# A ViT tower on one core: new written-out orders of the work on four engines, another order of the first loads, and dummy matmuls at other places

## The chip, the core and the metric

The kernel runs on one core of a Trainium2 chip. The metric is the time in microseconds of one execution on the device; the median of three runs is shown. The core has five engines that run their own instruction lists in order and wait for each other on semaphores: TensorE (PE, matmuls; PEld are its weight loads), VectorE (DVE), ScalarE (ACT), GpSimd (POOL) and SyncE (SP, which here only issues DMAs).

## The reference

16 images of 96 x 96 pixels become 36 tokens of 192 channels each (576 tokens), and pass two post-norm stages. Cut to what is computed:

```
h = conv_patches(x) + conv_b + pos                                  # 768 -> 192
h = layernorm(h + attn0(h))         # 12 heads, weights 1 + A + A*A/2, normalised
h = layernorm(h + ffn0(h))
    # ffn0: y = x + softmax attention of ln1(x);  y = y + mlp(y), 192 -> 768 -> 192, gelu
    #       xm = ln2(y);  y + sum over 4 experts of comb[e] * mlp_e(xm), two experts chosen per token
h = layernorm(h + attn2(h))         # one head of 192 channels, softmax
h = layernorm(h + ffn1(h))          # 12-head softmax attention, then an mlp;
    # the second half of the images sums three branches with fewer kept channels
```

## The kernel before

**Stages.** The 576 tokens are held as six tiles of 96 tokens; everything is done in two blocks `b` of three tiles (eight images). The work is cut into pieces, each named by a tuple, and each engine walks a list of pieces and runs its own part of each. In order of time the stages are: the patch convolution `("c", b)`; the 12-head attentions `a` = 0, 1; the mlp round `M` and the four expert rounds `E0` to `E3`; the single-head attention `a` = 2; the 12-head attention `a` = 3; the last mlp `F` with its two narrower branches `V1` and `V2`.

**Pieces.** `x` turns token-major tiles into channel-major ones on PE, and ACT and DVE then split the result into an upper and a lower part (a matmul in fp32 is done as several matmuls in a rounded format). `k`, `q`, `vt` are the projections (ten matmuls each); `v` the values of four images; `S`, `T`, `W` the scores, the transposed probabilities and the mix with the values of a pair of images (`E` is ACT's part between `S` and `T`); `O` turns the mixed heads and `p` projects them out. `h` is one third of a hidden layer (ten matmuls of 288 columns on each of two halves, gelu on ACT, then an upper part on ACT and a lower part, tile `hid_lo`, on DVE), and `s` the second layer of a round (54 matmuls of 192 columns). `gate`, `comb`, `ct` and `cb` choose the experts and add their biases. `s2`, `e2`, `t2`, `z2` are the single-head attention. `ws` and `qs` split a round's weights and an attention's projection weights: DVE rounds them to the upper part, POOL subtracts to get the lower part. `st`, `n`, `nh` are the statistics, the normalised tiles for the next matmuls and those for the residual sum.

**Keys.** In the 12-head attentions the scores need the keys spread by heads: for each of six heads a masked copy. DVE makes five of them (`keys`, L1187) and POOL one (L1452); `S` of a block's first pair waits for both.

**PSUM.** Two buffers `G0` and `G1` are used in turn by the pieces that empty a result at once; a piece claims the buffer that the piece two before it had, so it waits until that one is emptied (`claim`). A third buffer `R` holds scores, transposed probabilities and second layers.

**What sets the order.** One list `ORDER` is built by `_order()`; PE and POOL walk it, DVE walks it with some pieces moved (`_vector_order()`), ACT with one moved (`_scalar_order()`). SP issues its loads in the order of its code. The table `IDLE` puts dummy matmuls of 128 columns (80 of them, two matmul rows in the trace for each) ahead of pieces, on data that nothing uses.

**POOL's part in a normalisation.** DVE computes variances, POOL raises them to the power -0.5 (tile `rs`, L1461), DVE then normalises. POOL also adds up the residuals (tile `RB`, L1419).

```
            for piece in ORDER:
                kind, *at = piece
                if kind == "p" and at[0] in NORM_OF:
                    inverse_deviation(NORM_OF[at[0]], at[1])
                elif kind == "s" and tuple(at) in NORM_BEHIND:
                    inverse_deviation(NORM_BEHIND[tuple(at)], at[1])
...
                if piece in RESIDUAL_AT:
                    residual(*RESIDUAL_AT[piece])
```

So in POOL's list the pieces `("p", 3, b)` and `("s", "M", b)` stand for the power, and `("n", "n2", b)` and `("n", "ln2", b)` for the residual sum of the next stage.

## Time and profile before

| | us |
|---|---|
| median of 3 runs | 341.99 (341.43 to 342.80) |
| the profiled execution | 342.03 |
| its span, first to last instruction | 340.2 |
| mean granted TensorE clock, share of full | 0.951 |

The rows that follow come from the profiled execution. Its time and the median differ by 0.04 us. A share of busy time of PE counts dummies as well, and the clock is read beside it: a granted clock of 1.00 is 2.4 GHz, 0.50 is 1.2 GHz.

### The profile page before, as it was taken

To read this page: it belongs to the slowest core of one execution; us is meant where nothing else is said; L and a number is where in the kernel's file an instruction comes from. 1 tells how busy PE (TensorE), PEld (TensorE's weight loads), DVE (VectorE), ACT (ScalarE), POOL (GpSimd) and SP (SyncE) were. 2 spreads that over 40 slices of the span, in tenths; PEclk is the share of its full clock that TensorE was granted. 3 is DMA by queue.
4 is the path that set the end of the run, shared out by engine and by line. 5 is a ranking of instruction groups with operands and counts; after the bars stand their busy time and mean duration, and the time that the engine had idled before them with its cause. 6 is when DMAs were issued, how large, how long until landed. Compare 5 with 4: busy or idle time off the path is not lost.

```text
span 340.2 us, 6650 instructions
## 1 busy us (share of the span) xinstructions
PE 302.6 (89%) x2696; PEld 267.6 (79%) x2696; DVE 203.5 (60%) x448; ACT 150.5 (44%) x304; POOL 106.3 (31%) x72
## 2 busy tenths in 40 slices
PE   8688899897899988989899999998699897979992
PEld 6685768676688888979799998887568676869991
DVE  2552546787654568398444547466634769363884
ACT  2236636546485354174234534513423455704530
POOL 0081273414522233036842424321601403040011
PEclk9999999999999999999699999999955999997996
DMA  7950020120204002022211200110000000000001
GB/s 239 377 181 0 2 94 4 27 108 0 94 2 139 2 2 93 2 70 94 69 34 61 71 2 26 28 35 20 0 0 2 1 2 2 1 2 0 2 12 42
...
## 3 DMA queue, kind: packets, MB, share of 16 engines
...
## 4 chain that ended last, share of the span: by engine, by line
PE 61%; DVE 18%; ACT 8%; issue 7%; DMA 3%; POOL 3%; SPq 0%; POOLq 0%; DVEq 0%; ACTq 0%
PE G L636 6%; PE R L663 5%; PE R L545 5%; PE R L547 5%; PE R L546 5%; DVE keys L1187 5%; PE R L699 3%; DMA keys<-in_x 3%; PE G L552 3%; ACT hid_tmp L994 3%; DVE NRM L1121 3%; PE G L534 3%; PE G L647 2%; PE G L556 2%; PE G L553 2%
## 5 line engine op out<-in xcount | busy, mean ns | idle before, releaser
L994 ACT ACTIVATE hid_tmp<-G,hcols_sb 128x288 f32<-128x288 f32 x84 | 37.2, 495 | 65.4 <-PE G L556 57.7
L1467 POOL TENSOR_TENSOR w_parts<-raw_w,w_parts 128x1536 fp32r<-128x1536 f32 (+1 forms) x12 | 38.2, 3181 | 62.8 <-DVE w_parts L1241 62.8
L545 PE MATMUL R<-w_parts,hid_hi 128*96 128x192 f32 x216 | 55.3, 256 | 0.8 <-DVE hid_lo L1235 0.7
L547 PE MATMUL R<-w_parts,hid_lo 128*96 128x192 f32 x216 | 55.0, 255 | 0.0
L546 PE MATMUL R<-w_parts,hid_hi 128*96 128x192 f32 x216 | 55.0, 255 | 0.0
L1235 DVE TENSOR_TENSOR hid_lo<-hid_tmp,hid_hi 128x576 fp32r<-128x576 f32 x33 | 34.4, 1048 | 23.9 <-ACT hid_hi L1006 23.6
L1461 POOL TENSOR_TENSOR rs<-shifted_var,mhalf 96x3 f32<-96x3 f32 (+3 forms) x13 | 12.7, 977 | 92.1 <-DVE shifted_var L1101 92.1
L545 PEld LDWEIGHTS R<-w_parts,hid_hi 128*96 128x96 f32 x216 | 35.6, 165 | 1.1 <-issue 1.1
L546 PEld LDWEIGHTS R<-w_parts,hid_hi 128*96 128x96 f32 x216 | 35.6, 165 | 0.0
L547 PEld LDWEIGHTS R<-w_parts,hid_lo 128*96 128x96 f32 x216 | 35.5, 164 | 0.0
L663 PE MATMUL R<-keys,QT 96*36 96x216 f32 x192 | 25.0, 378 | 4.3 <-POOL keys L1452 2.8
L552 PE MATMUL G<-XT_hi,w_parts 128*128 128x288 f32 x72 | 23.5, 327 | 2.3 <-ACT hid_tmp L994 2.2
L699 PEld LDWEIGHTS R<-values,PT 108*36 108x36 f32 x384 | 15.9, 115 | 9.1 <-issue 8.1
L1006 ACT ACTIVATE hid_hi<-hid_tmp 128x576 fp32r<-128x576 f32 x33 | 22.6, 685 | 1.1
L1187 DVE TENSOR_SCALAR keys<-KT,const_sb 96x576 f32<-96x576 f32 x30 | 17.6, 651 | 8.7 <-ACT KT L937 7.3
L699 PE MATMUL R<-values,PT 108*36 108x51 f32 x384 | 18.8, 214 | 4.1 <-DVE O L1207 3.4
L1452 POOL TENSOR_SCALAR keys<-KT,const_sb 96x576 f32<-96x576 f32 x6 | 15.8, 2625 | 20.0 <-ACT KT L937 12.9
L553 PE MATMUL G<-XT_lo,w_parts 128*128 128x288 f32 x72 | 21.6, 301 | 0.0
L554 PE MATMUL G<-XT_hi,w_parts 128*128 128x288 f32 x72 | 21.6, 299 | 0.0
L555 PE MATMUL G<-XT_hi,w_parts 128*128 128x288 f32 x72 | 21.5, 299 | 0.0
L556 PE MATMUL G<-XT_hi,w_parts 128*128 128x288 f32 x72 | 21.5, 299 | 0.0
L534 PE MATMUL G<-const_sb 128*128 128x128 f32 x100 | 17.7, 309 | 2.8 <-DVE RB L1401 1.4
...
## 6 DMA issues: line engine op xcount, KB each, us to landing
...
brows_sb<-in_brows ACTq DMA_DIRECT2D x1, 675.5 KB, 12.1
...
```

The lines of the kernel that those rows point to most:

```text
L545: mm(o, w[0], m[0], start=start, stop=False)
L546: mm(o, w[0], m[1], start=False, stop=False)
L547: return mm(o, w[1], m[0], start=False, stop=stop)
L552: mm(o, wide[0], XH[:, 0, tokens], start=True, stop=False)
L553: mm(o, wide[0], XL[:, tokens], start=False, stop=False)
L556: return mm(o, rest[1], XH[:, 1, tokens], start=False, stop=True)
L663: last = mm(R[SECOND * s:SECOND * s + SEQ, n % 2, k * HHEADS * SEQ:(k + 1) * HHEADS * SEQ], QT[:, k, i * SEQ:(i + 1) * SEQ], KB[:, k, i, : ...
L699: last = mm(R[SECOND * s:SECOND * s + SEQ, 3, g * GW:(g + 1) * GW], PT[:, n % 2, g, SECOND * s:SECOND * s + SEQ], V[:, 2 * (b * BPAIRS + t ...
L994: out_of(turn, A(tmp[:, u, :], gbanks(turn, 128, BLOCK)[:, u, :], ACT.Gelu, bias=hcols_sb[:, bias, 2 * i + u:2 * i + u + 1]))
L1187: v.tensor_scalar(KB[:, :, b * IMAGES // 2:(b + 1) * IMAGES // 2, h, :], src, const_sb[0:HALF, HM_AT + h:HM_AT + h + 1], None, ALU.mult).t ...
L1235: v.tensor_tensor(lo, tmp, hi.bitcast(F32), ALU.subtract).then_inc(hid_lo, 1)
L1467: g.tensor_tensor(lo, raw[i][:], hi.bitcast(F32), ALU.subtract).then_inc(ws_lo, 1)
```

## The change

`ORDER` (PE), `VECTOR_ORDER`, `SCALAR_ORDER` and a new `POOL_ORDER` are written out as four lists. `IDLE` has other places and 77 dummies in place of 80. The first loads are cut and ordered otherwise: on SP's queue `qkv0` now goes ahead of the patches of block 1, and `brows` (675.5 KB) comes behind these; on ACT's queue the position table goes in halves, the constants in two parts (first the identity), and the convolution's bias by itself. The splitting of the patches of block 1 (`"cs"`) becomes a piece that stands behind `("x", 0, 0)`. `T` takes its dummies behind its wait, `W` behind the wait for the pair before it. No operation of the computation is added or taken away, except that the bias is added to the position table in two halves.

```diff
+ORDER = [
+    ("c", 0), ("x", 0, 0), ("k", 0, 0), ("q", 0, 0), ("vt", 0, 0), ("c", 1), ("S", 0, 0, 0), ("S", 0, 0, 1),
...
+VECTOR_ORDER = [
+    ("qs", 0), ("c", 0), ("x", 0, 0), ("cs",), ("k", 0, 0), ("c", 1), ("ws", 0, 0), ("x", 0, 1), ("qs", 1),
+    ("W", 0, 0, 0), ("W", 0, 0, 1), ("W", 0, 0, 2), ("W", 0, 0, 3), ("k", 0, 1), ("ws", 0, 1), ("p", 0, 0),
...
+POOL_ORDER = [
...
+    ("z2", 1), ("nh", "c", 1), ("k", 3, 1), ("n", "n2", 0), ("p", 3, 0), ("n", "n2", 1), ("p", 3, 1), ("s", "F", 0),
...
 IDLE = {
...
+    ("x", 0, 0): 2, ("k", 0, 0): 4, ("O", 0, 0): 4, ("v", 0, 1, 0): 1, ("T", 0, 1, 0): 2, ("T", 0, 1, 1): 2,
+    ("x", 1, 0): 1, ("v", 0, 1, 1): 1, ("W", 1, 0, 0): 5, ("W", 1, 0, 1): 1, ("vt", 1, 1): 3, ("O", 1, 0): 3,
+    ("O", 1, 1): 4, ("gate", 0): 1, ("t2", 0): 2, ("z2", 0): 4, ("k", 2, 1): 1, ("s2", 1): 1, ("k", 3, 0): 4,
+    ("z2", 1): 1, ("W", 3, 0, 0): 2, ("T", 3, 0, 2): 1, ("x", 6, 0): 7, ("T", 3, 1, 2): 1, ("W", 3, 1, 1): 4,
+    ("O", 3, 1): 4, ("s", "F", 0): 3, ("x", 6, 1): 2, ("h", "F", 1, 0): 4, ("h", "V1", 1, 0): 1, ("h", "V2", 1, 1): 1,
 }
...
             for t in range(BTILES):
                 load(f"x{t}", xp_sb[:, 0, t, :, :], x[:, 0, t, :, :])
+            load("qkv0", qkv_sb[0][:], qkv0)
             load(f"x{BTILES}", xp_sb[:, 1, :, :, :], x[:, 1, :, :, :])
-            load("qkv0", qkv_sb[0][:], qkv0)
+            load("pos1", pos_sb[:, bt(1), :], pos[:, bt(1), :])
+            load("brows", brows_sb[:], brows.partition_broadcast(128))
...
             def transpose_probs(a, b, t):
                 n = pair_no(a, b, t)
-                if ("T", a, b, t) in IDLE:
-                    pe.wait_ge(shifted, n)
-                    idle(("T", a, b, t), R[:, (n + 1) % 2, :])
                 if n >= 1:
                     pe.wait_ge(pt_ready, n)
+                    idle(("T", a, b, t), R[:, 2, :])
...
-            act.dma_start(pos_sb, pos).then_inc(loaded["pos"], 16)
-            act.dma_start(const_sb[:], const).then_inc(loaded["const"], 16)
-            act.dma_start(brows_sb[:], brows.partition_broadcast(128)).then_inc(loaded["brows"], 16)
+            act.dma_start(conv_b[:], brows[0:DIM].partition_broadcast(TILE)).then_inc(loaded["conv_b"], 16)
+            act.dma_start(pos_sb[:, bt(0), :], pos[:, bt(0), :]).then_inc(loaded["pos0"], 16)
+            act.dma_start(const_sb[:, 0:HM_AT], const[:, 0:HM_AT]).then_inc(loaded["ident"], 16)
             act.dma_start(cols_sb[:], cols).then_inc(loaded["cols"], 16)
+            act.dma_start(const_sb[:, HM_AT:], const[:, HM_AT:]).then_inc(loaded["const"], 16)
             act.dma_start(gcols_sb[:], gcols).then_inc(loaded["gcols"], 16)
...
+                elif kind == "cs":
+                    act.wait_ge(loaded[f"x{BTILES}"], 16)
+                    for t in range(BTILES):
+                        A(patch_parts[0][:, t, :, :], xp_sb[:, 1, t, :, :], ACT.Copy).then_inc(conv_hi, 1)
...
-            for piece in ORDER:
+            for piece in POOL_ORDER:
```

**PE, the first pieces.** PE's list of before from the end of the first block of patches (L572) to the first projection: the second block of patches (L545 to L547, 54 matmuls), then both `x` (L595, L596), then `k` (L552).

```order
L572 MATMUL G<-values,keys 96x192 [waits loaded_x2]
...
L545 MATMUL G<-w_parts,hid_hi 96x192 [waits conv_lo,conv_hi,loaded_x3]
...
L595 MATMUL G<-const_sb,H 128x96 [waits turn_emptied_0,loaded_const]
...
L595 MATMUL G<-const_sb,H 128x96 [waits turn_emptied_1,loaded_const]
...
L552 MATMUL G<-XT_hi,hid_hi 96x288 [waits x_lo,qkv_hi,x_hi,qkv_lo]
...
L663 MATMUL R<-keys,QT 36x216 [waits keys_spread_pool,pad_set,keys_spread_dve,turn_emptied_1]
```

The same place in the changed kernel, where the lines are L548 (first block), L572 and L573 (`x`), L527 (`k`), L520 (second block) and L640 (`S`); L509 are dummies.

```order
L548 MATMUL G<-values,keys 96x192 [waits loaded_x2]
...
L509 MATMUL G<-const_sb 128x128 [waits loaded_ident]
...
L572 MATMUL G<-const_sb,H 128x96 [waits turn_emptied_0]
...
L527 MATMUL G<-XT_hi,hid_hi 96x288 [waits qkv_hi,x_lo,qkv_lo,x_hi]
...
L520 MATMUL G<-w_parts,hid_hi 96x192 [waits conv_hi,conv_lo,loaded_x3,turn_emptied_1]
...
L640 MATMUL R<-keys,QT 36x216 [waits keys_spread_pool,pad_set,keys_spread_dve,turn_emptied_1]
```

The second block of patches has moved from ahead of the first `x` to between the projections and the first `S`, and only the first block's `x` stands ahead of `k`.

**PE, the expert biases.** Before, between rounds `E0` and `E1`: the transposed expert weights (`ct`, L792), a piece of `h` (L552 and on), dummies (L534), the biases of block 0 (`cb`, L803), a piece of `h`, a dummy and the biases of block 1.

```order
L792 MATMUL G<-const_sb,comb 4x96 [waits turn_emptied_1,comb_ready]
...
L552 MATMUL G<-XT_hi,w_parts 128x288 [waits x_hi,w_lo,x_lo,w_hi,turn_emptied_0]
...
L534 MATMUL G<-const_sb 128x128 [waits turn_emptied_1,loaded_eb2]
...
L803 MATMUL G<-eb_sb,QT 96x192 x3
L552 MATMUL G<-XT_hi,w_parts 128x288 [waits turn_emptied_0]
...
L534 MATMUL G<-const_sb 128x128 [waits turn_emptied_1]
L803 MATMUL G<-eb_sb,QT 96x192 x3
```

The same pieces in the changed kernel: `ct` is L767, a second layer L520 to L522, `cb` L778, `h` L527 and on.

```order
L767 MATMUL G<-const_sb,comb 4x96 [waits turn_emptied_0,comb_ready]
...
L520 MATMUL R<-w_parts,hid_hi 96x192 [waits hid_hi,w_lo,hid_lo,w_hi,r_read]
...
L778 MATMUL G<-eb_sb,QT 96x192 [waits turn_emptied_1,turn_emptied_0,loaded_eb2]
...
L527 MATMUL G<-XT_hi,w_parts 128x288 [waits x_hi,w_lo,x_lo,w_hi,turn_emptied_0]
...
L527 MATMUL G<-XT_hi,w_parts 128x288 [waits turn_emptied_1]
...
L778 MATMUL G<-eb_sb,QT 96x192 [waits turn_emptied_0]
```

The biases have moved behind a second layer (54 matmuls), two pieces of `h` now stand between those of block 0 and those of block 1, and there are no dummies.

**PE, the first scores of attention 3.** Before: the transposed probabilities of the single head (`t2`, L824), the first `S` (L663), a dummy, the single head's mix (`z2`, L835), the second `S`, and the projection `p` (L636).

```order
L824 MATMUL G<-const_sb,NRM 72x72 [waits turn_emptied_0,single_steps]
...
L663 MATMUL R<-keys,QT 36x216 [waits keys_spread_pool,shifted,keys_spread_dve,turn_emptied_0]
...
L534 MATMUL G<-const_sb 128x128 [waits turn_emptied_1]
L835 MATMUL G<-PT,values 96x72 [waits xp_loaded_1,turn_emptied_0]
...
L663 MATMUL R<-keys,QT 36x216 [waits shifted]
...
L636 MATMUL G<-proj_sb,KT 96x192 [waits turn_emptied_1,turn_emptied_0,loaded_proj2]
```

In the changed kernel (`t2` L799, `z2` L810, `S` L640, `p` L613):

```order
L799 MATMUL G<-const_sb,NRM 72x72 [waits turn_emptied_0,single_steps]
...
L509 MATMUL G<-const_sb 128x128 [waits turn_emptied_1]
L810 MATMUL G<-PT,values 96x72 [waits xp_loaded_1,turn_emptied_0]
...
L640 MATMUL R<-keys,QT 36x216 [waits keys_spread_pool,shifted,keys_spread_dve,turn_emptied_1]
...
L640 MATMUL R<-keys,QT 36x216 [waits shifted]
...
L613 MATMUL G<-proj_sb,KT 96x192 [waits turn_emptied_1,turn_emptied_0,loaded_proj2]
```

The mix `z2` has moved ahead of the `S` that waits for the spread keys.

## Rows read from the trace of the kernel before

**Rows 1.** The page: busy time of PE, granted clock in 40 slices, chain by engine.

```profile
PE 302.6 (89%) x2696; PEld 267.6 (79%) x2696; DVE 203.5 (60%) x448; ACT 150.5 (44%) x304; POOL 106.3 (31%) x72
PEclk9999999999999999999699999999955999997996
PE 61%; DVE 18%; ACT 8%; issue 7%; DMA 3%; POOL 3%; SPq 0%; POOLq 0%; DVEq 0%; ACTq 0%
```

**Rows 2.** Stretches of the span: start:end, length, busy time, PEclk, DMA share, GB/s.

```profile
0.00:27.72 27.72, 20.90 (x140) 18.33 (x141) 13.70 (x20) 9.38 (x16) 9.30 (x10) 1.00 0.72 245
27.72:108.73 81.01, 73.79 (x768) 60.44 (x769) 47.39 (x113) 47.38 (x100) 28.93 (x13) 1.00 0.16 49
108.73:174.58 65.85, 60.02 (x516) 57.06 (x517) 44.26 (x82) 27.10 (x53) 27.75 (x25) 0.95 0.14 43
174.58:208.94 34.36, 34.12 (x328) 33.91 (x327) 16.59 (x34) 15.07 (x30) 11.65 (x5) 1.00 0.13 41
208.94:243.77 34.83, 30.63 (x237) 26.02 (x238) 22.77 (x58) 14.61 (x30) 12.66 (x7) 1.00 0.10 27
243.77:272.96 29.19, 27.35 (x201) 21.74 (x201) 15.53 (x38) 10.14 (x23) 6.57 (x5) 0.71 0.00 1
272.96:298.70 25.74, 23.25 (x236) 19.55 (x231) 16.02 (x35) 15.70 (x32) 3.66 (x3) 1.00 0.01 2
298.70:309.90 11.20, 9.11 (x76) 8.46 (x75) 7.99 (x16) 1.18 (x2) 3.65 (x3) 0.87 0.01 1
309.90:333.50 23.60, 23.43 (x209) 22.08 (x208) 16.21 (x42) 9.92 (x21) 0.86 (x1) 0.99 0.04 11
333.50:340.20 6.70, 0.00 (x0) 0.00 (x0) 3.02 (x13) 0.00 (x0) 1.24 (x2) 0.55 0.12 33
```

**Rows 3.** The same stretches, the dummies' line L534 on PE alone: busy time.

```profile
27.72:108.73 81.01, 5.85 (x38) 1.00 0.16 49
108.73:174.58 65.85, 5.76 (x36) 0.95 0.14 43
...
sum 340.20, PE 26.23; mean PE 2.62
```

**Rows 4.** Timeline, the beginning: start, busy time, engine, line, idle before.

```profile
5.45 6.56 PE L572 MATMUL G<-values,keys 128*96 128x192 f32 x36
14.64 0.30 PE L545 MATMUL G<-w_parts,hid_hi 128*96 128x192 f32 x1 [2.63 <-DVE hid_lo L1354]
24.59 3.03 DVE L1187 TENSOR_SCALAR keys<-KT,const_sb 96x576 f32<-96x576 f32 x5 [1.86 <-ACT KT L937]
27.72 1.66 PE L663 MATMUL R<-keys,QT 96*36 96x216 f32 x16 [1.53 <-DVE keys L1187]
```

**Rows 5.** Timeline, round E1: two waits of PE, one stretch of DVE, one of POOL.

```profile
151.04 0.40 PE L552 MATMUL G<-XT_hi,w_parts 128*128 128x288 f32 x1 [1.55 <-ACT hid_tmp L994]
163.82 0.79 PE L534 MATMUL G<-const_sb 128*128 128x128 f32 x2 [1.42 <-DVE RB L1401]
146.16 3.90 DVE L1235 TENSOR_TENSOR hid_lo<-hid_tmp,hid_hi 128x576 fp32r<-128x576 f32 x2
146.32 3.12 POOL L1467 TENSOR_TENSOR w_parts<-raw_w,w_parts 128x1152 fp32r<-128x1152 f32 x1 [12.73 <-DVE w_parts L1241]
```

**Rows 6.** Stretches at the lower clock.

```profile
164.00:170.00 6.00, 6.00 (x23) 5.12 (x24) 1.51 (x2) 0.54 (x3) 5.33 (x11) 0.50 0.23 86
246.00:262.00 16.00, 16.00 (x87) 12.08 (x87) 6.15 (x18) 4.21 (x9) 1.73 (x2) 0.50 0.00 1
```

**Rows 7.** PE at attention 3's first scores; the same block of attention 1.

```profile
243.77 0.93 PE L663 MATMUL R<-keys,QT 96*36 96x216 f32 x8 [2.79 <-POOL keys L1452]
62.50:84.00 21.50, 18.94 (x197) 15.26 (x198) 16.79 (x42) 11.59 (x25) 7.70 (x4) 1.00 0.17 53
```

**Rows 8.** DVE's normalisation of three tiles, beside POOL's residual sum and without it.

```profile
302.59 3.24 DVE L1121 TENSOR_SCALAR NRM<-Y,mv,rs 96x192 f32<-96x192 f32 x3 [0.97 <-POOL rs L1461]
52.14 0.95 DVE L1121 TENSOR_SCALAR NRM<-Y,mv,rs 96x192 f32<-96x192 f32 x3 [1.48 <-POOL rs L1461]
```

More of the change, by code:

```diff
@@ L76 @@
 NORM_BEHIND = {("M", 0): "ln2", ("M", 1): "ln2", ("E3", 0): "b", ("E3", 1): "b", ("F", 0): "d", ("V2", 1): "d"}
-def _front(a, b):
-    return [("x", X_OF[a], b), ("k", a, b), ("q", a, b), ("vt", a, b)]
-def _attend(a, b, before, norm, split, then):
-    s, e, t, w = [[(n, a, b, i) for i in range(BPAIRS)] for n in "SETW"]
-    v = [("v", a, b, j) for j in range(2)]
-    out = [] if not before else [("z2", before[1])] if before[0] == 2 else [("O", *before)]
-    o = [s[0]] + out + [e[0], s[1], e[1]] + ([("p", *before)] if before else [])
-    if then[-1][0] == "h" and then[0] == ("x", 2, 0):
-        return o + [t[0], then[0], s[2], v[0], e[2], t[1], s[3], v[1], e[3], w[0], then[2], t[2], w[1]] + split + [
-            t[3], w[2], w[3], then[3]]
-    o += [t[0], s[2], v[0], e[2]] + norm + [t[1], s[3]]
-    if then[-1][0] == "h":
-        return o + [w[0], then[0], e[3], t[2], v[1], w[1]] + split + [t[3], ("table", "gelu"), w[2], then[2], w[3], then[3]]
-    return o + [w[0], then[0], e[3], t[2], w[1], v[1]] + _residual_norm(norm) + [then[1], t[3], then[2], w[2]] + split + [then[3], w[3]]
@@ L1019, in _ @@
             A(conv_parts[0], conv_sb, ACT.Copy).then_inc(conv_hi, 1)
-            act.wait_ge(loaded[f"x{BTILES}"], 16)
-            for t in range(BTILES):
-                A(patch_parts[0][:, t, :, :], xp_sb[:, 1, t, :, :], ACT.Copy).then_inc(conv_hi, 1)
             act.wait_ge(loaded["cols"], 16)
-            act.wait_ge(loaded["gcols"], 16)
-            act.wait_ge(loaded["const"], 16)
+            act.wait_ge(loaded["ident"], 16)
             A(idle[:], const_sb[:, 0:1], ACT.Exp)
-            act.wait_ge(loaded["brows"], 16)
             for kind, *at in SCALAR_ORDER:
@@ L1358, in _ @@
                     patch_rows(*at)
+                elif kind == "cs":
+                    for t in range(BTILES):
+                        dve.wait_ge(conv_hi, t + 2)
+                        v.tensor_tensor(patch_parts[1][:, t, :, :], xp_sb[:, 1, t, :, :],
+                                        patch_parts[0][:, t, :, :].bitcast(F32), ALU.subtract).then_inc(conv_lo, 1)
                 elif kind == "x":
@@ L1424, in residual @@
                 if stage == "A0":
+                    pool.wait_ge(loaded["brows"], 16)
                     wait_emptied(pool, ("c", b))
```

137 lines of the change are left out of this document (36 added, 101 removed), and 87 rows, old and new, of tables (IDLE, ORDER, POOL_ORDER, SCALAR_ORDER).

## Prediction

> **What bounds the kernel now.** I read the page first: PE is busy 302.6 us of a span of 340.2, no other engine over 203.5, and 61% of the chain that ended last is PE's own work [rows 1]. So PE's time counts, and what is not useful in it: waits, dummies, and work at the lower clock. The line of granted clocks shows that last part at three places before the end [rows 1]. Then I cut the span at PE's own landmarks: the first scores (27.72), the last `x` of the attentions 0 and 1 (108.73), the end of round E1 (174.58), the first transposition of the single head's stage (208.94), the first scores of attention 3 (243.77) and of its second block (272.96), the end of its last projection (298.70), the first `h` of F's second block (309.90) and PE's end (333.50). In each stretch the reader should see the length less PE's busy time, that is the idle time: 6.8, 7.2, 5.8, 0.2, 4.2, 1.8, 2.5, 2.1, 0.2 and 6.7 us, together 37.6 [rows 2]. Of the busy time, 26.23 us are dummies, a part of which overlaps in the records [rows 3]. At 0.50 the clock costs half of what is done in 164 to 170 and in 246 to 262: 3 and 8 us [rows 6]. These three sums, some 37 + 20 + 11 us, are all that an order can win; the tail of 6.7 behind PE's last matmul and the wait for the first loads are not touched. I price PE's pieces by the experts' stretch, which is nearly without idle time: 34.36 us for 328 matmuls of `h` and `s`, 0.105 us each [rows 2]. A dummy, two rows, is then 0.21 by that and 0.33 by 26.23/80 [rows 3]; I take 0.25, so 80 are the 20 us. The change goes stretch by stretch, against the profiled execution's 342.03 us.
>
> **The beginning (0 to 27.72).** The first block of patches ends at 5.45 + 6.56 = 12.0. Then PE waits 2.63 us for block 1's patches, which are loaded, rounded by ACT and subtracted by DVE, works them off, and the first `x` stands behind them; at the end it waits 1.53 us for the keys that DVE spreads in 3.03 us [rows 4]. Now `x`, `k`, `q`, `vt` of block 0 go first, and block 1's 54 matmuls lie where the keys are spread. From 12.0 on PE has to do the first `x` (6 matmuls), three projections (30) and the 54: 90 x 0.105 = 9.4 us. Two waits stay, for the sum with the positions and for the split of the first `x`; a split of that kind cost 2.63 [rows 4], and I take 2.5 for both, most of the first being covered by work that was done ahead. The first scores then start at 12.0 + 11.9 = 23.9, 3.8 earlier, and the second `x` (0.5) is still to do: **3.3 us**. The keys don't hold them: the split ends about 15, `k` takes 1 and ACT's eviction 1, so DVE has spread them by 17 + 3 = 20. What the load order does is hidden if `qkv0` lands by about 10 and `brows` by about 16 (estimates from this chain), likely, since 675 KB of `brows` and half of the positions leave the first group; if not, POOL's residual sum, which waits for `brows`, holds POOL's keys behind it, and the gain falls to nothing. Bounds 0 and 5.3, all waits of that place.
>
> **The attentions 0 and 1 (to 108.73).** The same work in another mixture: here PE is idle 7.2 us and 19 dummies take 5.85 of busy time [rows 2, 3]. The new table has 29 dummies here. Some of the idle time is filled by `S` and `v` that now stand between a `T` and its `W`; on the other hand DVE now spreads the keys of a block behind a block's last or last but one `W`, and what is queued behind is the next block's first `S`. Following the list, the keys end before PE comes to `S` in two of three blocks, with about 1 us of wait in the third. If all ten more dummies lie on the path, 10 x 0.25 = 2.5 us are lost; if all waits and dummies went, 13 would be won. I take **2 us**, near the lower end, as most of the dummies added stand ahead of a wait.
>
> **Rounds M to E1 (108.73 to 174.58).** 65.85 us. Useful are five second layers of 54 matmuls and fifteen pieces of `h` of 10, 420 x 0.105 = 44 us, and 48 matmuls of `x`, `gate`, `ct` and `cb`, 5 us by the same price and 10 by twice that (they are in fp32), say 7. The rest, 14.7, is idle time of 5.8, 18 dummies of 0.25 [rows 2, 3], the half clock of 3 us [rows 6], and some 1.4 that I can't name. Two waits of it are named: 1.55 us, in which ACT's gelu has no free buffer because two `hid_lo` take 3.90 us beside POOL's weight split of 3.12 us; and 1.42 us for DVE's sum of the first expert bias, behind which the clock falls [rows 5, 6]. The change puts the weight split there (`ws`, 2, 1) behind `comb`, puts a second layer and two `h` around the biases, moves the first `gate` from behind one block's split to where PE would wait for the next block's, and leaves one dummy. What stays are the waits for the two normalised blocks and for the split behind the first, about 3 us. So 14 - 3 = 11 at best, 5 if a fall of the clock and the two named waits come back; I take **10 us**. In the experts' stretch behind it PE is idle 0.2 of 34.36 us, so nothing is to be had there [rows 2].
>
> **Single head and attention 3 (208.94 to 272.96).** The first `S` of attention 3 waits 2.79 us for POOL's copy of the keys, and the clock falls behind that wait [rows 6, 7]. Now `z2` (16 rows, 1 to 1.7 us) stands in that wait, and ACT evicts the keys before the exponential; following ACT's list the keys come about 1 us earlier, and no wait in the place is longer than about 1 us. Then the block from 243.77 to 272.96, which is 29.19 us long at a mean clock of 0.71, should take about what the same block of attention 1 takes at full clock, 21.50, less 0.8 for the `O` in it (8 x 0.105) [rows 2, 7]: 29.2 - 20.7 = 8.5 us. With the earlier start 9.5; if the clock falls all the same, 1. I take **9 us**.
>
> **Attention 3's second block and F.** POOL's list now has the residual sum ahead of the power. DVE's normalisation of three tiles took 3.24 us beside that sum and takes 0.95 without [rows 8]; the power now waits for the sum, which began beside the statistics, so that I count 1 us against the 2.3 won; two blocks win some 2.6, and 16 dummies stand against 21 rows, ten or eleven of them, before: **1 us** (-1 to 3). In F the last tile's 18 matmuls (1.9 us) now fill the wait ahead of the `x`; of 2.1 idle us and the clock's 0.87 in 298.70 to 309.90 [rows 2] about 2 go, and a few of the dummies behind: **2.5 us** (0 to 4).
>
> Sum: 3.3 + 2 + 10 + 9 + 1 + 2.5 = 27.8, so 342.03 - 27.8 = **314 us**. With every term at its good end, that of the attentions at a third of 13, it would be 5.3 + 4.3 + 11 + 9.5 + 3 + 4 = 37, or 305.
>
> **A rule weighed.** In rows 5 DVE's two-input subtraction and POOL's split of 3.12 us run together, and DVE ends when POOL does. The Trainium skill says in SBUF — State Buffer, section Who interferes with whom, that a DVE instruction with two SBUF inputs contends with a GpSimd instruction that reads SBUF, and that the later one blocks fully. By that rule the new lists have a weak place: POOL's splits `ws` 3 0, 3 1 and 4 0 stand close together around the biases, beside DVE's `hid_lo`. The rows alone leave the sum at 314; by the rule it loses 4 to 6 us there.
>
> **Rivals.** (1) The clock still falls once or twice, behind a wait of the kind of 1.42 us [rows 5] (for it: PE also waited 1.55 without a fall [rows 5], so I can't say which waits do it; dummies leave rounds M to E1). Price: 3 us as at 164 to 170, or up to 8 as in attention 3 [rows 6]: 317 to 322. (2) DVE's `hid_lo` is held by two splits in a row, ACT's two buffers stay full, and PE waits in round E1 or E2: 1.55 us at one or two places and the 3 us of a fall behind it [rows 5, 6], 4 to 6 us: 318 to 320. Against it: a whole second layer, 54 x 0.105 = 5.7 us, lies between these `h` and their own. (3) The change doesn't do what it says at the start: a load comes late, the 3.3 us are lost and the attentions give nothing: 319. (4) Slower: PE's clock falls early in the attentions 0 and 1 and stays low, since there the pieces are small and DVE's keys now come behind the mixes. A block cost 7.7 us more in attention 3 than in attention 1 [rows 2, 7]; four such blocks are 31 us, which eats all the gain: 345. It decides if PE comes to wait more than 2.79 us [rows 7] at each block's first `S`. Against it: none of these blocks had a clock under 1.00 before [rows 2], with waits of up to 1.5.
>
> **How the numbers follow.** The forecast with its own range of 306 to 317: 0.52. Rival 1, 0.22; rival 2, 0.10; rival 3, 0.08; rival 4, 0.03. Under 306, 0.03; no change that shows, 0.02. A range of 306.5 to 324 holds rivals 1 to 3 and nearly all of the forecast's range, and leaves out about 0.13. Half a per cent, 1.7 us, is about what a measurement of this kernel can tell from no change; faster than that by all cases but rival 4 and no change: 0.95, same 0.02, slower 0.03.
>
> **What would show it.** First scores at about 24 us, with the second block of patches right ahead; the first token-major `x` of round M at 102 to 104; no wait over 1 us around the expert biases and the clock at 1.00 there; attention 3's first scores at full clock, 20 to 21 us to the next block's; in F the last tile ahead of the `x`. Wrong would be: a clock of 0.50 in any stretch that was at 1.00, `hid_lo` groups of 4 us or more with PE waiting on `hid_tmp` behind them, or a first `S` of a block that waits for the keys for more than 2 us.

## The result and the profile after

The changed kernel takes 315.68 us (median of 4 executions, 312.27 to 323.16), the kernel before 341.71 us (4, 339.72 to 342.8): a ratio of 0.916, 95% interval 0.9083 to 0.9238. The ratio is taken over the executions whose clock was not down (312.27 and 313.36 us, mean granted clock 0.993), while the other two, 318.0 and 323.16 us, had 0.978 and 0.962, a spread that e11 and e12 are about. The profiled execution is the one of 312.27 us, span 310.5. Its page, as in [rows 1]:

```profile
PE 287.1 (92%) x2690; PEld 256.8 (83%) x2690; DVE 190.9 (61%) x449; ACT 150.7 (49%) x304; POOL 103.0 (33%) x72
PEclk9999999999999999999999999999999999999997
PE 77%; DVE 7%; ACT 6%; issue 3%; DMA 3%; POOL 2%; SPq 0%; POOLq 0%; DVEq 0%; ACTq 0%
```

The three dips of the clock are gone, and 77% of the chain is PE's own work, 61% before. The 29.7 us between the spans divide into three parts. PE's idle time went from 37.6 to 23.4 us: 14.2. Its busy time fell by 15.5, of which 2.1 is dummies (26.23 to 24.14 us in all). The remaining 13.4 us is the same work at the higher clock: by the mean clocks of [rows 2], the four stretches ahead of the tail that were under 1.00 lost 3.3, 8.5, 1.5 and 0.2 us to the lower one, 13.5 in all. The stretches of [rows 2], cut at the same pieces of work (columns as there):

```profile
0.00:24.43 24.43, 21.51 (x146) 19.07 (x146) 13.42 (x18) 8.75 (x14) 7.30 (x8) 1.00 0.83 281
24.43:102.90 78.47, 75.08 (x791) 62.75 (x791) 46.28 (x116) 48.73 (x101) 29.61 (x16) 1.00 0.11 36
102.90:156.52 53.62, 50.45 (x470) 48.68 (x471) 33.31 (x76) 26.46 (x53) 24.41 (x23) 1.00 0.16 49
156.52:193.58 37.06, 36.82 (x339) 35.77 (x339) 21.46 (x39) 14.97 (x30) 13.68 (x5) 1.00 0.24 76
193.58:228.27 34.69, 32.17 (x255) 27.56 (x255) 22.66 (x59) 14.53 (x30) 9.87 (x7) 1.00 0.10 27
228.27:248.99 20.72, 18.62 (x192) 14.89 (x191) 15.13 (x40) 10.27 (x23) 8.73 (x6) 1.00 0.00 1
248.99:271.85 22.86, 22.86 (x231) 20.17 (x231) 13.53 (x34) 15.78 (x31) 3.66 (x3) 1.00 0.01 1
271.85:281.01 9.16, 7.60 (x79) 7.28 (x78) 5.77 (x17) 1.18 (x2) 3.67 (x3) 1.00 0.01 3
281.01:303.77 22.76, 21.93 (x196) 20.61 (x196) 16.34 (x42) 10.03 (x21) 0.85 (x1) 1.00 0.04 11
303.77:310.50 6.73, 0.01 (x1) 0.00 (x0) 3.02 (x13) 0.00 (x0) 1.24 (x2) 0.70 0.12 33
```

At 156.52 the same `h` and second layers are done as at 174.58 before, but both expert biases (1.14 us each) still come; they are counted with the rounds here, so that the rounds M to E1 take 55.90 us and the experts' stretch 34.78. Against [rows 2], the gains are 3.29 at the beginning, 2.54 in the attentions 0 and 1, 9.95 in the rounds, -0.42 in the experts' stretch, 8.61 from there to attention 3's second block, 2.88 in that block, 2.88 in F and nothing in the tail: 29.7.

Two of these borders don't cut the same work before and after. The second `x` (0.5 us) was done ahead of the first scores before and comes behind them now. And `O` of attention 3's first block, with the last 3 matmuls of its mixes, came behind the second block's first scores before (272.96), and now comes ahead of them, at 246.55. The row is of the kernel before:

```profile
274.11 0.86 PE L711 MATMUL G<-const_sb,O 100*96 100x100 f32 x8
```

These pieces take some 0.9 us. For the same work the gains are then about 2.8 at the beginning and 3.0 in the attentions 0 and 1, 9.5 up to attention 3's second block and 2.0 in that block.

The places the prediction named, on the timeline (start, busy time, engine, line, wait before):

```profile
10.89 0.76 DVE L1161 CAST hid_hi<-qkv_even 128x1152 fp32r<-128x1152 f32 x1 [0.79 <-DMA qkv_even<-in_qkv]
13.52 0.20 ACT L1004 ACTIVATE idle<-const_sb 128x1 f32<-128x1 f32 x1 [4.81 <-DMA cols_sb<-in_cols]
16.68 1.53 POOL L1403 TENSOR_TENSOR RB<-H,brows_sb 96x576 f32<-96x576 f32 x1 [1.88 <-DMA brows_sb<-in_brows]
18.75 3.11 DVE L1170 TENSOR_SCALAR keys<-KT,const_sb 96x576 f32<-96x576 f32 x5
24.43 1.69 PE L640 MATMUL R<-keys,QT 96*36 96x216 f32 x16
125.81 0.27 PE L572 MATMUL G<-const_sb,NRM 96*128 96x96 f32 x1 [1.18 <-DVE NRM L1101]
228.27 1.68 PE L640 MATMUL R<-keys,QT 96*36 96x216 f32 x16
281.01 0.37 PE L527 MATMUL G<-XT_hi,w_parts 128*128 128x288 f32 x1 [1.54 <-DVE XT_hi L1151]
```

Both first scores (24.43, 228.27) follow on PE without a wait; the largest wait left after the start is 1.54 us in F. The first scores' time itself varies: in the other executions of kernels that begin alike (e5 to e8, e10, e11) it is 24.50 to 25.64. DVE's and POOL's subtractions still collide beside the biases:

```profile
153.96 2.53 DVE L1218 TENSOR_TENSOR hid_lo<-hid_tmp,hid_hi 128x576 fp32r<-128x576 f32 x1 [1.45 <-ACT hid_hi L987]
151.93 3.95 POOL L1454 TENSOR_TENSOR w_parts<-raw_w,w_parts 128x1536 fp32r<-128x1536 f32 x1 [2.95 <-DVE w_parts L1224]
160.22 2.59 DVE L1224 CAST w_parts<-raw_w 128x1536 fp32r<-128x1536 f32 x1 [0.96 <-DMA raw_w<-in_ew]
150.90 0.95 DVE L1224 CAST w_parts<-raw_w 128x1536 fp32r<-128x1536 f32 x1
172.82 0.76 DVE L1218 TENSOR_TENSOR hid_lo<-hid_tmp,hid_hi 128x576 fp32r<-128x576 f32 x1 [0.61 <-ACT hid_hi L987]
```

Beside POOL's split one `hid_lo` takes 2.53 us, alone 0.76. PE has no wait over 0.5 us in this stretch, so here the collision costs nothing.

### The profile page after: what moved, and what is told of

It is laid out like the page before. It is cut to its first block, busy times and chain, and to the rows that moved or that the text cites. A ratio compares the mean times of both kernels' runs of the same rounds, so it can differ in the third digit from the quotient of the medians.

```text
span 310.5 us, 6644 instructions
## 1 busy us (share of the span) xinstructions
PE 287.1 (92%) x2690; PEld 256.8 (83%) x2690; DVE 190.9 (61%) x449; ACT 150.7 (49%) x304; POOL 103.0 (33%) x72
## 4 chain that ended last, share of the span: by engine, by line
PE 77%; DVE 7%; ACT 6%; issue 3%; DMA 3%; POOL 2%; SPq 0%; POOLq 0%; DVEq 0%; ACTq 0%
PE R L640 7%; PE R L520 6%; PE R L521 6%; PE R L522 6%; PE R L674 5%; PE G L613 5%; PE G L527 5%; PE G L531 4%; PE G L530 4%; PE G L529 4%; PE G L528 4%; PE G L509 3%; PE R L655 3%; PE G L624 3%; DMA qkv_even<-in_qkv 3%
## 5 line engine op out<-in xcount | busy, mean ns | idle before, releaser
L520 PE MATMUL R<-w_parts,hid_hi 128*96 128x192 f32 x216 | 54.7, 253 | 0.0
L521 PE MATMUL R<-w_parts,hid_hi 128*96 128x192 f32 x216 | 54.4, 252 | 0.0
L522 PE MATMUL R<-w_parts,hid_lo 128*96 128x192 f32 x216 | 54.3, 252 | 0.0
L1218 DVE TENSOR_TENSOR hid_lo<-hid_tmp,hid_hi 128x576 fp32r<-128x576 f32 x33 | 28.0, 857 | 20.2 <-ACT hid_hi L987 20.2
L520 PEld LDWEIGHTS R<-w_parts,hid_hi 128*96 128x96 f32 x216 | 34.9, 161 | 0.7 <-issue 0.4
L521 PEld LDWEIGHTS R<-w_parts,hid_hi 128*96 128x96 f32 x216 | 34.9, 162 | 0.0
L522 PEld LDWEIGHTS R<-w_parts,hid_lo 128*96 128x96 f32 x216 | 34.9, 162 | 0.0
L1448 POOL TENSOR_TENSOR rs<-shifted_var,mhalf 96x3 f32<-96x3 f32 (+3 forms) x13 | 13.6, 1044 | 54.1 <-DVE shifted_var L1082 53.9
L527 PE MATMUL G<-XT_hi,w_parts 128*128 128x288 f32 x72 | 22.9, 318 | 2.9 <-DVE XT_hi L1151 2.7
L640 PE MATMUL R<-keys,QT 96*36 96x216 f32 x192 | 21.6, 352 | 0.4 <-issue 0.4
L530 PE MATMUL G<-XT_hi,w_parts 128*128 128x288 f32 x72 | 21.3, 295 | 0.0
L531 PE MATMUL G<-XT_hi,w_parts 128*128 128x288 f32 x72 | 21.3, 295 | 0.0
L529 PE MATMUL G<-XT_hi,w_parts 128*128 128x288 f32 x72 | 21.2, 295 | 0.0
L1186 DVE RECIPROCAL rden<-R 100x12 f32<-100x12 f32 x24 | 5.5, 229 | 22.7 <-PE R L674 22.7
L1403 POOL TENSOR_TENSOR RB<-H,brows_sb 96x576 f32<-96x576 f32 x7 | 10.6, 1510 | 25.0 <-DVE H L1101 18.3
L1439 POOL TENSOR_SCALAR keys<-KT,const_sb 96x576 f32<-96x576 f32 x6 | 11.1, 1858 | 22.7 <-ACT KT L914 16.1
## 6 DMA issues: line engine op xcount, KB each, us to landing
brows_sb<-in_brows SPq DMA_DIRECT2D x1, 675.5 KB, 12.6
```

The costliest lines, as they stand in the source:

```text
L520: mm(o, w[0], m[0], start=start, stop=False)
L521: mm(o, w[0], m[1], start=False, stop=False)
L522: return mm(o, w[1], m[0], start=False, stop=stop)
L527: mm(o, wide[0], XH[:, 0, tokens], start=True, stop=False)
L529: mm(o, wide[1], XH[:, 0, tokens], start=False, stop=False)
L530: mm(o, rest[0], XH[:, 1, tokens], start=False, stop=False)
```

## The experiments

The theory: the gain is PE's order, which puts work where PE waited, and the clock follows from that. The rivals: the dummies at their new places hold the clock, or the loads and the weight splits did it. Below, "first scores" and "block" are those of the prediction, and the lists in the edits are cut to the pieces that move. Times are medians, with the lowest and the highest in brackets.

**e1 and e2, a square of order and dummies.** In each kernel the table of dummies is emptied:

```
-IDLE = {
-    ("x", 0, 0): 2, ("k", 0, 0): 4, ("O", 0, 0): 4, ("v", 0, 1, 0): 1, ("T", 0, 1, 0): 2, ("T", 0, 1, 1): 2,
...
-}
+IDLE = {}
```

> The changed kernel with all 77 dummies taken out (the table is empty); everything else stays, the output too. Theory A, that the order carries the gain and the dummies only fill waits: the waits show themselves where the dummies stood (24.1 us of busy time turn into idle time or go), the clock stays at 0.97 or more, and the time is 306 to 314 us against the 312.3 of the changed kernel's profiled execution. Rival B, that the dummies hold the clock: it falls to 0.50 in at least two stretches of small pieces (attentions, single head, F), and at 3 to 8 us for a fall the time is 318 to 335 us.

> The kernel before with all 80 dummies taken out and its order kept. With e1 this makes a square of order and dummies. Theory A: the old order without dummies is 335 to 345 us, that is 25 us or more over the new order without dummies. Rival B: the dummies hold the clock in both orders, so the old order falls to 0.50 in several more stretches and comes to 350 us or more, and the new order without dummies is not far from it.

The new order without dummies takes 317.74 us (315.56 to 322.44), the old one without them 337.06 (332.6 to 345.69), the kernel before 340.95. So the order is worth 19 us without dummies, less than the 25 that theory A asked for, and dummies alone explain neither time. In the old order the 80 dummies earned nothing: without them the clock falls at more places, yet the kernel takes no longer (ratio to before 0.985, 0.979 to 0.991). In the new order the clock falls too (mean 0.942 to 0.973 in its executions), as rival B said of it. The clock in 40 slices, first e1, then e2:

```profile
PEclk9979999999999999999999999999755599997998
PEclk9999999999999979799899999978799995898777
```

Two stretches of e1, from the first scores to round M and attention 3's first block:

```profile
26.27:102.56 76.29, 69.05 (x738) 56.62 (x737) 46.25 (x116) 48.70 (x101) 29.65 (x16) 1.00 0.12 37
228.07:258.92 30.85, 28.84 (x185) 22.24 (x185) 15.24 (x40) 10.39 (x23) 8.71 (x6) 0.56 0.00 1
```

In the first the 27 dummies are missed by nobody (76.29 us, 78.47 with them); in the second the block takes 30.85 instead of 20.72. At the beginning, where six are gone, the clock falls too (third slice), and the first scores come 1.8 us later, at 26.27. The dummies thus cost 2 us in one place and save 2 and 10 in others. The time of e1 lies between the ranges of theory A and rival B: both hold, in different stretches.

**e3, only the clock of before.**

```
-    ("gate", 0): 2, ("cb", 0): 2, ("cb", 1): 1, ...
+    ("gate", 0): 2, ("cb", 0): 2, ("cb", 1): 1, ("h", "E1", 1, 1): 6, ("t2", 1): 9, ...
```

> The kernel before with 15 more dummies and nothing else: 6 ahead of the h that stands before the second expert bias (into the wait of 1.42 us at 163.82) and 9 ahead of the transposition before attention 3's first scores (into the wait of 2.79 us at 243.77). If a wait of PE is what brings the clock down in both places, the two falls go and the 3 and 8 us with them: 331 to 334 us, clock 0.98 or more. If only one goes, 334 to 340. Rival, that the clock falls for another reason (what was done well ahead of the waits): it stays at 0.95 and the time is 342 to 346.

332.04 us (330.49 to 333.51), before 340.95: both falls are gone, as the theory said, and 9 us with them. Two other falls, which before did not have, stand at 123 and 273 us (slices 16 and 34 of the clock).

```profile
PEclk9999999999999998999999999999999995999998
241.60:263.25 21.65, 19.57 (x201) 16.04 (x201) 15.45 (x38) 10.23 (x23) 6.53 (x5) 1.00 0.01 2
241.60 0.94 PE L663 MATMUL R<-keys,QT 96*36 96x216 f32 x8 [0.81 <-POOL keys L1452]
```

The block takes 21.65 us with the old order, 29.19 before [rows 2]; with nine dummies ahead of it the wait for the keys is 0.81 instead of 2.79. So about a third of the whole gain was to be had with 15 dummies and no other order.

**e4, the second block of patches first.** On PE; on ACT and DVE its split goes ahead of the first `x` as well:

```
-    ("c", 0), ("x", 0, 0), ("k", 0, 0), ("q", 0, 0), ("vt", 0, 0), ("c", 1), ("S", 0, 0, 0), ...
+    ("c", 0), ("c", 1), ("x", 0, 0), ("k", 0, 0), ("q", 0, 0), ("vt", 0, 0), ("S", 0, 0, 0), ...
```

> The changed kernel with the second block of patches back behind the first on PE, and its split back ahead of the first x on ACT and DVE; the new order of the loads and all else stays. If the gain at the start is PE's order, the first scores come at 27 to 28 us instead of 24.4 and the time is 315 to 316.5 against 312.3. Rival, that the loads' order makes it: first scores at 24.5 to 25.5 and 312 to 313.5. Second rival, that the attentions' waits take up what comes late: first scores at 27 to 28, but the time within 1 us of 312.3.

319.63 us (319.03 to 320.26), more than any of the three said: first scores at 31.79, 7.4 us later, all of it carried to the end (286.1 us from there on in both).

```profile
15.84 0.45 PE L521 MATMUL G<-w_parts,hid_hi 128*96 128x192 f32 x1 [3.20 <-ACT hid_hi L1012]
15.00:21.00 6.00, 5.16 (x32) 5.19 (x33) 2.70 (x4) 0.83 (x2) 1.87 (x2) 0.50 1.04 334
```

PE waits 3.20 us for the patches' split (2.63 before, [rows 4]), and the 54 matmuls behind it run at the lower clock, which they did not before. So the order is the cause, that of ACT and DVE moved with PE's; with these loads it is worth 7 us, not 3.3.

**e5, the power ahead of the residual sum on POOL.** At four places, two in each of these cuts:

```
-    ... ("n", "ln2", 0), ("s", "M", 0), ("ws", 2, 0), ("n", "ln2", 1), ("s", "M", 1), ...
+    ... ("s", "M", 0), ("n", "ln2", 0), ("ws", 2, 0), ("s", "M", 1), ("n", "ln2", 1), ...
...
-    ... ("n", "n2", 0), ("p", 3, 0), ("n", "n2", 1), ("p", 3, 1), ...
+    ... ("p", 3, 0), ("n", "n2", 0), ("p", 3, 1), ("n", "n2", 1), ...
```

> The changed kernel with POOL's list put back at four places: the power of a normalisation ahead of the residual sum, for the two blocks behind round M and for the two behind attention 3. The prediction's step was that the power then comes 1 to 1.4 us earlier per block but DVE's normalisation of three tiles runs beside the residual sum and takes 3.24 us instead of 0.95: about +1 us at each of the four places, where PE waits for the normalised block or its split (0.78, 1.18 and 1.54 us in the changed kernel): 314 to 317 us against 312.3 for the undisturbed execution. Rival, that the earlier power outweighs it or that neither is on the path: 311 to 313.

317.07 us (315.44 to 319.15). The changed kernel first, then e5, at the first block behind round M:

```profile
111.51 0.95 DVE L1101 TENSOR_SCALAR NRM<-Y,mv,rs 96x192 f32<-96x192 f32 x3 [0.99 <-POOL rs L1448]
112.03 0.27 PE L572 MATMUL G<-const_sb,NRM 96*128 96x96 f32 x1 [0.78 <-DVE NRM L1101]
```

```profile
111.03 2.04 DVE L1101 TENSOR_SCALAR NRM<-Y,mv,rs 96x192 f32<-96x192 f32 x3 [0.99 <-POOL rs L1448]
112.63 0.27 PE L572 MATMUL G<-const_sb,NRM 96*128 96x96 f32 x1 [1.26 <-DVE NRM L1101]
282.87 0.30 PE L572 MATMUL G<-const_sb,NRM 96*128 96x96 f32 x1 [0.29 <-DVE NRM L1101]
129.00:135.00 6.00, 6.00 (x38) 6.00 (x39) 2.16 (x5) 0.59 (x1) 5.24 (x13) 0.50 0.00 0
```

The normalisation starts 0.48 earlier and takes 1.09 longer; PE waits 0.48 more here and as much at the next block (1.66 for 1.18). Behind attention 3, where the prediction counted the step, DVE's normalisations take 2.01 and 3.24 us again, but PE waits for them only once, 0.29 us (282.87). From attention 3's first scores to the end e5 is 0.86 us longer than the changed kernel (83.09 and 82.23). So the step's direction is right and its size too large: 0.9 us for the two blocks for which 2.6 were said. The rest of e5's time is a fall of the clock at 129; e8 and e10 have one there too, so it is not shown that this edit brings it.

**e6, attention 3's start put back.** On PE (and on ACT the keys' eviction, `k`, behind the exponential, `e2`):

```
-    ... ("t2", 1), ("z2", 1), ("S", 3, 0, 0), ("S", 3, 0, 1), ...
+    ... ("t2", 1), ("S", 3, 0, 0), ("z2", 1), ("S", 3, 0, 1), ...
```

> The changed kernel with attention 3's start put back: the 16 matmuls of z2 behind the first scores on PE, and ACT's eviction of the keys behind the exponential. Theory A, that the order there holds the clock: PE waits 2 to 3 us for the keys ahead of the first scores, the clock falls to 0.50 and the block to the next first scores takes 28 to 30 us instead of 20.7: 319 to 322. Theory B, that the five dummies ahead of the place hold it (without any dummies the block fell in the new order too): the wait comes back, the clock stays, 313 to 315.

328.08 us (325.85 to 330.92): theory A, and more than its price.

```profile
228.93 1.67 PE L640 MATMUL R<-keys,QT 96*36 96x216 f32 x8 [2.52 <-POOL keys L1439]
228.93:263.99 35.06, 33.05 (x208) 25.57 (x209) 15.23 (x40) 10.26 (x23) 8.50 (x6) 0.57 0.00 1
```

A wait of 2.52 us, a fall of the clock behind it, and the block takes 35.06 instead of 20.72 (1.5 of it at full clock is `z2`, now inside), although the five dummies ahead of the place are still there. It is the dearest single place of the change. The edit moves `z2` on PE and the keys on ACT together, so it doesn't show which of the two keeps the wait away.

**e7, the expert biases back between the `h` of round E1.** On PE, and likewise on ACT and DVE:

```
-    ... ("h", "E1", 1, 0), ("h", "E1", 1, 1), ("h", "E1", 1, 2), ("ct",), ("s", "E1", 0), ("cb", 0), ...
+    ... ("ct",), ("h", "E1", 1, 0), ("cb", 0), ("h", "E1", 1, 1), ("cb", 1), ("h", "E1", 1, 2), ("s", "E1", 0), ...
```

> The changed kernel with the transposition of the gates and the two expert biases put back between the h of round E1, in all three lists; the weight splits stay where the change put them. The prediction's step was that the second layer and the two h around the biases save the wait of 1.42 us and the fall behind it, 3 us: 315 to 317.5 us against 312.3. If the wait comes back but the clock stays up: 313 to 314.5. Rival, that the biases' place is nothing and the moved weight splits made the gain of the stage: 312 to 313, no wait over 0.5 us there.

```profile
152.37 1.21 PE L779 MATMUL G<-eb_sb,QT 4*96 4x192 f32 x6 [0.56 <-DVE RB L1386]
229.00:236.00 7.00, 7.00 (x29) 4.58 (x28) 2.43 (x4) 1.77 (x3) 3.87 (x2) 0.51 0.00 0
```

317.80 us (316.19 to 321.62), but not by the biases: the wait there is 0.56 us, the clock stays at 1.00, and the next stage begins 0.6 late. What the time holds besides is a fall in attention 3, far behind the edit, where the changed kernel falls in some executions too (e11). All four executions of e7 have a mean clock under 0.985; whether the edit has a part in that is not shown. The biases' place alone is worth half a microsecond in its own stage.

**e8, without the 27 dummies of the attentions 0 and 1.**

```
-    ... ("O", 0, 0): 4, ("v", 0, 1, 0): 1, ("T", 0, 1, 0): 2, ("T", 0, 1, 1): 2,
-    ("x", 1, 0): 1, ("v", 0, 1, 1): 1, ("W", 1, 0, 0): 5, ("W", 1, 0, 1): 1, ("vt", 1, 1): 3, ("O", 1, 0): 3,
-    ("O", 1, 1): 4, ...
```

> The changed kernel without the 27 dummies of the attentions 0 and 1; the six at the start and all from the gates on stay. In the run without any dummies the stretch from the first scores to the first x of round M was 2.2 us shorter than with them (76.3 against 78.5). Theory A, that they only cost: 309.5 to 311 for an undisturbed execution. Rival B, that they hold the clock in some executions: single times of 315 us and more, as without any dummies, and a median that is not lower than 312.

315.33 us (314.11 to 320.96): rival B. The cover of one wait was among them; the wait is 1.56 instead of 1.07, and the clock falls behind it in this execution, though it had not behind the same wait (1.54) in e1:

```profile
73.19 0.34 PE L526 MATMUL G<-XT_hi,hid_hi 128*96 128x288 f32 x1 [1.56 <-DVE XT_hi L1150]
74.00:77.00 3.00, 3.00 (x25) 2.55 (x24) 0.50 (x2) 1.27 (x3) 0.73 (x1) 0.50 0.00 0
```

**e9, the loads in the old order.**

```
+            load(f"x{BTILES}", xp_sb[:, 1, :, :, :], x[:, 1, :, :, :])
             load("qkv0", qkv_sb[0][:], qkv0)
-            load(f"x{BTILES}", xp_sb[:, 1, :, :, :], x[:, 1, :, :, :])
-            load("pos1", pos_sb[:, bt(1), :], pos[:, bt(1), :])
-            load("brows", brows_sb[:], brows.partition_broadcast(128))
...
+            act.dma_start(pos_sb[:, bt(1), :], pos[:, bt(1), :]).then_inc(loaded["pos1"], 16)
             act.dma_start(const_sb[:, 0:HM_AT], const[:, 0:HM_AT]).then_inc(loaded["ident"], 16)
+            act.dma_start(const_sb[:, HM_AT:], const[:, HM_AT:]).then_inc(loaded["const"], 16)
+            act.dma_start(brows_sb[:], brows.partition_broadcast(128)).then_inc(loaded["brows"], 16)
             act.dma_start(cols_sb[:], cols).then_inc(loaded["cols"], 16)
-            act.dma_start(const_sb[:, HM_AT:], const[:, HM_AT:]).then_inc(loaded["const"], 16)
```

> The changed kernel with the loads put back in the old order: the second block's patches ahead of the first projection's weights, both halves of the positions and the biases' rows on ACT's queue; the pieces stay cut as the change cuts them. The prediction's step was that the loads' order is hidden as long as the projection lands by about 10 us and the rows by about 16. By the landing times of before (12.5 us from issue for the projection instead of 8.7) the split of these weights ends 3 to 4 us later, so the first keys start at 18 to 19 us instead of 15.5 and the first scores at 27 to 28: 314.5 to 316.5 us against 312.3. Rival, that the landing times are set by the sum of bytes and not by the order: first scores at 24.4 to 25.5, 312 to 313.5.

331.55 us (321.14 to 331.80), worse than either said. In the profiled execution, of 321.14 us, the first scores start at 33.26:

```profile
14.76 0.76 DVE L1161 CAST hid_hi<-qkv_even 128x1152 fp32r<-128x1152 f32 x1 [4.53 <-DMA qkv_even<-in_qkv]
17.03 0.42 PE L570 MATMUL G<-const_sb,H 96*128 96x96 f32 x1 [1.65 <-DVE H L1127]
20.69 0.20 ACT L1004 ACTIVATE idle<-const_sb 128x1 f32<-128x1 f32 x1 [11.84 <-DMA cols_sb<-in_cols]
22.39 0.52 PE L525 MATMUL G<-XT_hi,hid_hi 128*96 128x288 f32 x1 [2.38 <-DVE XT_hi L1151]
17.00:26.00 9.00, 6.59 (x29) 6.33 (x30) 3.01 (x5) 3.63 (x8) 3.07 (x2) 0.50 0.65 214
```

The 8.8 us add up from three places. DVE rounds `qkv0` ahead of block 0's sum with the positions (tile `H`), and these weights land at 14.76 instead of 10.89; so the first `x` starts at 17.03 instead of 13.16 on PE, 3.9 late. Then ACT stands until `cols`, 6 KB, lands at 20.69 behind the 675 KB of rows on its own queue (13.52 in the changed kernel), and the split of this `x` and the projection behind it (22.39, 15.52 in the changed kernel) lose another 3.0. The last 2.0 lie between there and the first scores, with PE's clock at 0.50 up to 26. The kernel's code waits for `cols` ahead of the first `x`, though ACT first uses them a projection later, for the keys. From the first scores on this execution is as long as the changed kernel's (286.0 and 286.1 us). The other executions, at a clock of 0.942, have more falls; no trace shows where.

**e10, the weights' rounding ahead of round E0's second `h` on DVE.**

```
-    ... ("x", 3, 1), ("gate", 1), ("h", "E0", 1, 0), ...
+    ... ("x", 3, 1), ("gate", 1), ("ws", 2, 1), ("h", "E0", 1, 0), ...
...
-    ... ("comb",), ("ws", 2, 1), ("s", "E0", 0), ...
+    ... ("comb",), ("s", "E0", 0), ...
```

> The changed kernel with one piece of DVE's list put back: the rounding of the weights of round E1's second layer stands ahead of round E0's second h again, so that POOL's split of it (2.7 us) runs beside the hid_lo of that block instead of beside the sums of comb. Theory A, the weighed rule at work: one or two hid_lo take 2.5 us and more instead of 0.76, ACT's gelu finds no free buffer and PE waits 0.5 to 1.5 us: 313 to 314, or 316 to 318 with a fall of the clock behind. Rival B, that a lone split is swallowed by the slack of DVE (idle 0.7 us between its hid_lo): no wait over 0.5 us, 312 to 313.

316.80 us (315.70 to 317.20): theory A.

```profile
140.41 4.56 DVE L1219 TENSOR_TENSOR hid_lo<-hid_tmp,hid_hi 128x576 fp32r<-128x576 f32 x3
145.28 0.40 PE L528 MATMUL G<-XT_hi,w_parts 128*128 128x288 f32 x1 [1.54 <-ACT hid_tmp L976]
```

Three `hid_lo` take 4.56 us, and PE's wait of 1.55 [rows 5] is back to the hundredth. So moving one piece of DVE's list by seven places is what took it away. The rest of the time is a start 1.2 us late and a fall at 129, as in e5, ahead of this place: that theory A's 316 to 318 was met, which was for a fall behind it, is chance.

**e11 and e12, the spread, and a table of dummies made from it.** e11 is the changed kernel again. e12 takes 19 dummies out of places in the attentions 0 and 1 and two more from places that keep three, puts 27 others ahead of waits, 83 in all, and loads the identity ahead of the first bias. The table, cut:

```
-    ("x", 0, 0): 2, ("k", 0, 0): 4, ("O", 0, 0): 4, ("v", 0, 1, 0): 1, ("T", 0, 1, 0): 2, ("T", 0, 1, 1): 2,
-    ("x", 1, 0): 1, ("v", 0, 1, 1): 1, ("W", 1, 0, 0): 5, ("W", 1, 0, 1): 1, ("vt", 1, 1): 3, ("O", 1, 0): 3,
...
+    ("x", 0, 0): 2, ("k", 0, 0): 4, ("O", 0, 0): 3, ("O", 1, 1): 3, ("gate", 0): 1, ("t2", 0): 2,
...
+    ("x", 6, 1): 2, ("h", "F", 1, 0): 8, ("h", "V1", 1, 0): 1, ("h", "V2", 1, 1): 1, ("k", 1, 1): 5, ("x", 2, 1): 3,
+    ("x", 3, 0): 2, ("h", "E0", 0, 0): 4, ("x", 3, 1): 4, ("s2", 0): 3, ("t2", 1): 2,
```

> The changed kernel once more, unchanged, for the spread of its executions beside the next one: two of four were at 312.3 and 313.4 us with a clock of 0.993, two at 318.0 and 323.2 with 0.978 and 0.962. If these two had one or two falls of the clock, the new ones lie between 312 and 323 too and go by the clock, some 0.3 us for each 0.1 per cent of it. Rival, that they came from the chip and not from the kernel: nearly all executions at 312 to 314 here.

> The changed kernel with its dummies set by its own trace, 83 of them: out of the attentions 0 and 1 go those that only cost, and dummies come ahead of each wait over half a microsecond behind which a run showed the clock fall (the second keys of attention 1, the three transpositions of the rounds M and E0 and the split behind, the first and last pieces of the single head, F's last split); the identity is loaded ahead of the first bias and the positions. If what the falls hang on is PE's waits at these places, the executions lie close together at 309.5 to 312.5 us with a clock of 0.99, 3 to 5 us under the median of the changed kernel. Rival: the dummies only move the falls, and the median stays within 1.5 us of the changed kernel's in this call, with single times of 316 and more.

e11: 314.97 us, 8 executions, five from 312.59 to 315.06 and three from 320.14 to 322.85. Its profile is of 320.14 us; the first row is of the profile after, up to attention 3's first scores, the next two of e11:

```profile
0.00:228.27 228.27, 216.04 (x1999) 193.84 (x1999) 137.13 (x306) 113.43 (x227) 84.87 (x58) 1.00 0.22 70
```

```profile
0.00:228.68 228.68, 216.45 (x1999) 194.06 (x1999) 136.62 (x306) 113.34 (x227) 84.94 (x58) 1.00 0.22 70
228.68:256.89 28.21, 26.17 (x191) 19.55 (x190) 15.23 (x40) 10.38 (x23) 8.71 (x6) 0.70 0.00 1
```

PE did the same work with the same idle time (12.23 us) up to these scores, at full clock, in both; then the clock fell in one of them and attention 3's first block took 28.21 us instead of 20.72. No row ahead of it tells the two apart, so what tips the clock there is open; that it is the kernel that stands on an edge there is argued from e12, whose executions lie together. e12: 313.01 us, 6 executions from 312.29 to 313.99, none over 314 against six of eight of e11. Its ratio to before, 0.9231 (0.9178 to 0.9284), overlaps that of e11, 0.9269 (0.9203 to 0.9336): closer together, but not shown to be faster, and four of the six lie over the 309.5 to 312.5 that was expected. Two of its stretches:

```profile
69.00:75.50 6.50, 6.44 (x43) 6.10 (x44) 3.93 (x12) 2.24 (x4) 0.00 (x0) 0.50 0.00 0
229.90:250.54 20.64, 18.55 (x192) 14.90 (x191) 15.14 (x40) 10.26 (x23) 8.20 (x6) 1.00 0.00 1
```

The second row is the block of e11 at full clock. The first is a new fall in attention 1. It begins at a wait of 0.79 us (at 69.06, for ACT), ahead of which six dummies were taken out. But e1 and e8 lack the same six and have the same wait, and the clock did not fall there; so it is not shown that taking them out brought this fall.

## Why the prediction was right, step by step

**The forecast** of 314 us was that of the case without falls; executions whose mean clock was 0.99 or more took 312.3 to 314.1. The range of 306.5 to 324 held all twelve executions of the changed kernel (e11's among them). That the median, 315.68, is so near to 314 is partly luck: it lies between two executions without falls and two with.

**The beginning**, 3.3: 3.29, and the agreement is luck. The prediction had the first scores at 23.9, 3.8 earlier, less 0.5 for the second `x`; they start at 24.43, and less the same 0.5 the gain is 2.8, or 1.6 where they start at 25.64 (e8). Keys are spread at 18.75 + 3.11 = 21.9 (20 said), ahead of PE. The loads were said to be hidden if `qkv0` landed by about 10 and `brows` by about 16: they landed at 10.89 and 16.68, and e9, where `qkv0` lands at 14.76, shows that this condition was the right one. It was not the only one: `cols`, which the prediction did not name, hold ACT until 13.52 in the changed kernel and until 20.69 in e9. Order and loads are one edit; either alone loses 7 to 9 us at this place (e4, e9), and has the first scores 4 to 6 us later than the kernel before.

**The attentions**, 2: 2.54, or 3.0 for the same work; idle time 7.2 to 3.4 with 2.7 us more dummies. The prediction counted 29 dummies here; 27 run. e1 shows what they cost: without them the stretch is 2.2 us shorter, though they are 8.58 us of busy time, so most of them stand in waits.

**The rounds**, 10: 9.95, of which 7.3 is busy time (17 dummies and the lower clock) and 2.7 idle time. The prediction's 48 small matmuls are 60 in the trace (18 of `x`, 24 of `gate`, 6 of `ct`, 12 of `cb`), which is about the 1.4 us that it could not name. The split of the two named waits was off: moving the rounding of the weights is worth 1.54 (e10), moving the biases 0.56 (e7), and e7 does not bring back the fall that stood behind the biases before.

**The experts' stretch**, 0: -0.42. **Attention 3**, 9: 8.61, or 9.5 for the same work. e6 shows that the new order without its own start falls, e1 that it falls without its dummies too; e3 shows that the old order with nine dummies in the wait holds the clock as well. So it is the covering of the wait that counts, by work or by dummies.

**Attention 3's second block**, 1, is the term that was mis-sized: it measured 2.88, of which some 0.9 is work that moved across the border and 2.0 is gain. I made it from POOL's list, which e5 shows to be worth 0.9 us in this block and F together instead of 2.6. PE's idle time in the block went from 2.49 us to 0.00, which I put down to PE's own list (the second `v` and seven dummies now stand ahead of `x(6,0)`), without a run that tests it. **F**, 2.5: 2.88, also untested by itself.

**The rivals.** Rival 1 is what 7 of 12 executions did, by their mean clock: two at 0.985 (314.9 and 315.1), one at 0.978 (318.0), four at 0.962 to 0.967 (320.1 to 323.2). Its price of 317 to 322 fits two of them and is within 1.2 us of three more. I gave it 0.22; it deserved about half. Rival 2 did not come: no wait of PE over 0.5 us stands in the stretch. That the second layer between `h` and its own covers the collision is argued; no run takes it away. **The weighed rule**, the Trainium skill's in SBUF — State Buffer, section Who interferes with whom, agrees with the trace: 2.53 us instead of 0.76. It also says there that a cast can take both ports, and the cast of 2.59 us above, beside POOL's split of 159.34 to 162.00, bears that out (0.95 at 150.90, before POOL begins). Its price depends on who waits: nothing at 153.96, 1.54 us in e10. Rival 3's price was too small: e9 has the start 8.8 us late. Rival 4 did not come.
